# A two-layer graph network on one core: the columns' means moved to the front of ScalarE's step

**Profiler page.** One profiled execution on the slowest core, in us unless ns is written; L12 is line 12 of the kernel. 1 busy time (PEld: TensorE's weight loads), 2 busy tenths in 40 slices (PEclk: granted clock), 3 DMA queues, 4 the chain that ended last, 5 costly groups with the idle time before them and its releaser, 6 DMA issues. The chain is left out here.

```text
span 3167.8 us, 66159 instructions
## 1 busy us (share of the span) xinstructions
PE 2809.5 (89%) x14271; PEld 2366.8 (75%) x14458; DVE 2326.0 (73%) x8913; ACT 2190.4 (69%) x8065; POOL 1618.8 (51%) x1765
## 2 busy tenths in 40 slices
PE   0999979999998999998999999999996878787886
PEld 0777768787887878787887888888885766666665
DVE  4899857676767767666767777777776777777775
ACT  0777757777777777776777777777775666666665
POOL 1000176666666666666666554451001677677665
PEclk9999989999999999999999999999998999999998
DMA  4566656776776766676775767767775445555553
GB/s 162 186 219 223 220 181 220 219 232 201 233 239 194 231 227 220 216 239 193 233 238 190 250 239 244 243 239 250 243 238 176 142 146 166 158 165 164 158 165 103
DMA packets 309503, 649.79 MB, mean 205 GB/s; under 512 B 63915, under 2 KB 180491, under 8 KB 308824
## 3 DMA queue, kind: packets, MB, share of 16 engines
q1 hardware_dynamic: 211056, 506.86, 47.1%
q0 software_dynamic: 64896, 111.94, 13.1%
q10 hardware_dynamic: 33512, 30.57, 2.9%
HBM read 354.98 MB, written 300.99 MB: 207 GB/s over the span
## 5 line engine op out<-in xcount | busy, mean ns | idle before, releaser
L761 POOL DMA_INDIRECT got<-edge_records,e_idx x232 | 223.5, 963 | 562.2 <-DVE e_idx L988 492.2
L483 PE MATMUL ps_colT<-ident,mean 128*128 128x128 f32 x900 | 193.5, 299 | 247.5 <-ACT mean L475 247.5
L816 PE MATMUL ps_z1b<-w1s_sb,xT_tile 128*128 128x256 f32 x1560 | 372.6, 382 | 4.6 <-issue 1.7
L816 PE MATMUL ps_z1a<-w1s_sb,xT_tile 128*128 128x256 f32 x1568 | 371.9, 380 | 1.6
L816 PE MATMUL ps_z2a<-w2s_sb,hT 128*128 128x256 f32 x1568 | 370.4, 379 | 3.1 <-issue 1.3
L816 PE MATMUL ps_z2b<-w2s_sb,hT 128*128 128x256 f32 x1560 | 368.5, 379 | 3.1 <-ACT hT L910 0.3
L483 PEld LDWEIGHTS ps_colT<-ident,mean 128*128 128x128 f32 x900 | 113.4, 149 | 315.3 <-ACT mean L475 307.4
L816 PEld LDWEIGHTS ps_z2a<-w2s_sb,hT 128*128 128x128 f32 x1568 | 298.2, 190 | 55.3
L816 PEld LDWEIGHTS ps_z2b<-w2s_sb,hT 128*128 128x128 f32 x1560 | 296.7, 190 | 55.1
L816 PEld LDWEIGHTS ps_z1b<-w1s_sb,xT_tile 128*128 128x128 f32 x1560 | 300.6, 193 | 39.5
L816 PEld LDWEIGHTS ps_z1a<-w1s_sb,xT_tile 128*128 128x128 f32 x1568 | 299.1, 191 | 38.1
(11 more groups left out here) (174 smaller groups left out, 7130.6 us busy)
## 6 DMA issues: line engine op xcount, KB each, us to landing
xT_tile<-xT SPq DMA_DIRECT2D x195, 512.0 KB, 5.4
x_tile<-x SPq DMA_DIRECT2D x195, 512.0 KB
h_all<-h_tile SPq DMA_DIRECT2D x195, 512.0 KB
out<-o_tile SPq DMA_DIRECT2D x195, 512.0 KB
self_x<-own ACTq DMA_DIRECT2D x225, 128.0 KB
h_all<-col_out SPq DMA_DIRECT2D x225, 128.0 KB
own<-h_all SPq DMA_DIRECT2D x225, 128.0 KB
x_own<-self_x SPq DMA_DIRECT2D x225, 128.0 KB
```

Source lines behind the costliest of these rows:

```text
L483: te.transpose(b["ps_colT"][buf][:, h, :], b["mean"][buf][:, h * P:(h + 1) * P], ident[:])
L761: nc.gpsimd.indirect_dma_start(got[:, q, :], None, v["recs"], bass.IndirectOffsetOnAxis(v["e_idx"][:, q:q + 1], 0)).then_inc(rec_got, 16)
L816: last = te.matmul(z[:, r, :], aT[:, r, h, :], w[:, h, :], start=False, stop=(r == 1 and h == H - 1))
```

**Starting point.**

- median of 3 runs: 3161.48 us (3160.25 to 3169.12)
- the profiled execution: 3169.93 us, span 3167.8 us
- PE, busy in the span: 2809.5 us (89%)
- DVE: 2326.0 us (73%)
- ACT: 2190.4 us (69%)
- POOL: 1618.8 us (51%)
- 500 to 1900 us: PE, ACT, DVE, POOL busy: 1328.66, 1038.38, 996.86, 906.49 us
- granted clock, mean of the span: 0.974

**Task.**

```python
def _sage_conv(x, src, dst, Wl, bl, Wr, num_nodes):
    agg = segment_sum(x[src], dst, num_segments=num_nodes)
    cnt = segment_sum(ones, dst, num_segments=num_nodes)
    mean = agg / maximum(cnt, 1.0)[:, None]
    out = mean @ Wl.T + bl + x @ Wr.T
    norm = linalg.norm(out, axis=-1, keepdims=True)
    return out / maximum(norm, EPS)

h = relu(_sage_conv(x, src, dst, W1l, b1l, W1r, n))
h = _sage_conv(h, src, dst, W2l, b2l, W2r, n)
x = _layernorm(x + h, axis=-1)
```

**Modification.** ScalarE's step in the sweep made the means of the columns due (and stored their own rows) late, after the squares of the next layer-1 tile and before those of layer 2. Now these come first in the step, before the copy of the transposed h.

```diff
             def step(i, k, now=None, before=None, early=False):
                 u = PAIRS * i + k
+                for block, j in beside(TURN, k, now, before):
+                    col["mean"](act, block, j)
+                    col["mean"](act, block, j + 1)
+                    store_own(block, j)
                 delayed(act, i, k, 1, early, lambda: copy_hT(u))
                 act.wait_ge(z1_normed, u + 1)
                 if k % 2 == 0:
...
                     squares_1(i, k + 1)
                 elif k == PAIRS - 1:
                     squares_1(i + 1, 0)
-                for block, j in beside(TURN, k, now, before):
-                    col["mean"](act, block, j)
-                    col["mean"](act, block, j + 1)
-                    store_own(block, j)
                 delayed(act, i, k, 1, early, lambda: squares_2(i, k, (k + 1) % 2))
```

**Outcome.** The edit cost 5.6% of the run time.

The changed kernel takes 3342.17 us (median of 4 runs, 3335.98 to 3342.45) against 3162.16 us for the kernel before: the ratio is 1.056, interval 1.054 to 1.0581. That is 180 us, four times the loss that was forecast.

A forecast was written before the change was run, and what follows sets the result against it. A near tie was taken to bound the stretch: GpSimd's beat of 46.7 us a block, TensorE 1 to 2.5 us under it. Late copies were to cost 1.4 to 2.4 us over 24 blocks, about 45 us: 3206 us, range 3175 to 3236.

The forecast's parts named there:

- the change hurts, and where: ScalarE's copy of hT in steps 1 and 4: it waits for VectorE's sums, second layer's matmuls start 1.6 us later; slower 0.84.
- which bound gives way: Column blocks: TensorE's path grows to 48.1 to 49.1 us a block against GpSimd's beat of 46.7 us.
- the slack: Column blocks: everything but GpSimd, TensorE first, needs 44.8 to 45.8 us, leaving 1 to 2.5 us under GpSimd's beat.
- the gaps of a block: TensorE's path in steps 1 and 4: late copies of hT add some 3.3 us a block.
- about nothing is won: Steps 0 and 3: TensorE's wait of 0.47 to 0.70 us goes, but two means (0.9 us) stand ahead of the copy.
- the sum: Column blocks: 1.4 to 2.4 us lost a block, over 24 blocks about 45 us.
- the few blocks where GpSimd is late: Column blocks in which GpSimd is late by more: the change was to cost nothing there.
- The strongest way to the other side: Early means let TensorE use half of VectorE's stalls spread to ScalarE (31.7 us), slack takes late copies: about 3145 us.

**Why the loss was foreseen and its size was not.**

Put together, the traces give one simple account. TensorE's layer 2 waits in each step for a copy that ScalarE makes of the transposed h. "Gaps" are TensorE's four idle times of a block, one each in steps 0, 1, 3 and 4, by its timeline; "block" is a block of column work in which the clock did not fall. "Idle copies" are useless copies on ScalarE, put into the kernel before ahead of the copy of the transposed h in steps 1 and 4.

| kernel | gaps, us | block, us | block minus gaps | clock, 500 to 1700 us |
|---|---|---|---|---|
| before, with four idle copies | 2.92 | 47.84 | 44.9 | 1.00 |
| as changed, but the stores left late | 3.68 | 48.51 | 44.8 | 1.00 |
| means and stores early in steps 1 and 4 alone | 4.41 | 49.30 | 44.9 | 1.00 |
| before, with six idle copies | 5.01 | 49.93 | 44.9 | 0.97 |
| as changed | 6.10 | 50.92 | 44.8 | 0.95 |

TensorE's work of a block is 44.9 us, its gaps come on top one for one, and above some 46.7 us they set the time: in these five kernels VectorE waits for GpSimd's last scatter in only one or two blocks, in the kernel before in 22. The kernel before had 1.17 us of gaps in its usual block, 46.1 us, and so lay just under GpSimd's 46.7.

- **The main cause of the 180 us: the copy of the transposed h comes late, behind the means and the issue of two stores, and in most blocks TensorE's clock falls behind the gaps that this makes.** 28 blocks without a fall would take 1425.8 us, 100 us more than the 1325.7 us before; the falls bring the other 57 us of the 157 us by which the two traces differ there. With only the stores put back to their old place the kernel took 3201.94 us, with only the copy put back ahead of the means 3209.32 us, in place of 3342.17 us. Each of the two gives back most of the loss, since each also takes away most or all of the falls (none and 7 are left, of 36).
- **Right: the change hurts, and where.** The prediction said that in steps 1 and 4 the means need sums that VectorE makes only at the end of the step before, so ScalarE would wait with the copy behind them. The trace shows 83.0 us of this wait in 1200 us, and with the means early in those two steps alone the kernel took 3223.27 us against 3165.61.
- **Right: which bound gives way.** GpSimd's beat of 46.7 us gives way to TensorE's path, and the slack, put at 1 to 2.5 us, absorbs a part: of 4.9 us more gaps a block, 4.2 us arrive in a block without a fall.
- **Wrong: the gaps of a block, put at 3.3 us more than before.** They are 4.9 us more. The step that failed is the list of what moves ahead of the copy: the prediction priced two means in each step and left out the two stores that move with them, though the diff shows them. They add 0.35 to 0.78 us to the gap of each of the four steps, 2.4 us a block. With the stores left late and the means early, the gaps in steps 1 and 4 were 1.55 and 1.51 us (1.6 forecast), a block took 48.51 us (48.1 to 49.1 forecast) and the kernel 3201.94 us (3206 forecast): that is near the case that the prediction had worked out, and not the change. It is in part luck that the sums meet: the gaps grew by 2.5 us there and not by 3.3, and the prediction counted 24 blocks where the traces have 28.
- **Wrong: "about nothing is won" in steps 0 and 3.** By the same omission. The gaps of 1.02 and 0.55 us there are longer than the waits of 0.70 and 0.47 us that they replace. With the stores left late they were 0.42 and 0.20 us, a small gain. And more follows: TensorE, no longer held by the means, comes sooner to the next step and waits longer there, 2.33 and 2.20 us where it waited 1.72 and 1.52 us with these two steps left as they were.
- **Wrong: the sum took each microsecond of gap at its length.** TensorE's clock had no term. Behind gaps of 2.0 to 2.3 us the eight matmuls of layer 2 often took 2.9 to 3.4 us in place of 1.89. Six idle copies in place of four made the gap 1.0 us longer in two steps, and cost 94 us where the lengths sum to 58 us. The trace of the kernel before had the sign. Behind seven of its eight longest gaps between 480 and 1700 us the clock fell, as here, where the granted clock is 0.66 from 1145 to 1150 us and the four transposes of h take 1.06 in place of 0.60 us:

```profile
1145.62 0.69 PE L483 MATMUL ps_colT<-ident,mean 128*128 128x128 f32 x2 [3.74 <-ACT mean L475]
...
1147.38 1.06 PE L842 MATMUL ps_hT<-ident,h_tile 128*128 128x128 f32 x4
```

- **Overlooked: GpSimd's beat is not steady.** 46.7 us is the usual block; the mean is 47.35 us, as the last scatter lands 2 to 3 us later in eight blocks, those in which the large loads go out right behind it. The prediction allowed for "the few blocks where GpSimd is late", but not that the change could make more of them.
- **The strongest way to the other side did not come about.** Early means in the two old steps alone, where they should have helped, took 3207.94 us. VectorE then waits 167.5 us for GpSimd's last scatter, 28 times, and the beat is 48.70 us a block.

On the stores: the Trainium skill, page "DMA: Bandwidth & Descriptors", section "Issuing engines are not separate DMA queues", says that to start a DMA takes the issuing engine's sequencer some time, which is usually small relative to the DMA itself. The traces agree on the size (0.54 us to issue two stores; 3.7 us median from issue to landing with the means early in steps 0 and 3 alone). But a small time ahead of the one copy that TensorE waits for is paid in full.

What stays open: why the clock falls behind one gap of 2.0 or 2.2 us and not behind the next of the same length (36 of 51 gaps in the changed kernel, 21 of 31 of about 2.0 us with six idle copies); and whether SyncE's transfers alone make the last scatter land later when the means are early in steps 0 and 3.

**What to carry to other kernels.**

List everything that moves with an edit, the issue of transfers too, and ask of each what stands right behind it on its engine: here the issue of two stores ahead of one copy, 0.6 us on average in each of four steps of a block, was worth 140 us together with its echo in the clock. Work that needs a neighbour's last result belongs late in the step, behind what others wait for. Where TensorE's idle gaps near 2 us, a further microsecond can cost more than its length (94 us in place of 58 here), so compare blocks of a loop one by one and not by their mean.

**What the runs showed of the hardware that was not expected.**

- TensorE's granted clock can fall after an idle gap of 2.0 us (bias matmul 0.60 us in place of 0.39, the eight behind it 3.41 us in place of 1.89), in the midst of a stage in which TensorE is busy for 90% of the time. Over all traces it fell behind none of 155 gaps of 1.4 to 1.84 us, behind 21 of 31 gaps of 1.95 to 2.04 us and behind 43 of 79 gaps of 2.16 to 2.36 us. One such fall costs 1.7 us, nearly the gap itself.
- Whether it falls differs between blocks that are alike: with gaps of 2.2 and 2.3 us in each, blocks of 54.27 us (two falls), 50.92 us (none) and 52.54 us (one) follow each other in the changed kernel. A gap of 3.33 us in the kernel before had no fall behind it.
- The engine that waits for GpSimd's last scatter goes on 3.2 to 3.9 us after the scatter's start when the large load is issued about 2 us after it or later, and 5.0 to 6.6 us when it is issued between 1.4 us before and 1.3 us after it, in two kernels. The loop that waits for it then runs at 48.70 us a block on average in place of 47.35, with the same transfers. That the load is the cause was not tried by itself.
